# A graph attention layer in which the mask on the log counts moves from the counting rounds to the first head

## The edit

The mask is no longer applied by VectorE in the counting rounds; SyncE stores a round's logarithms as ScalarE leaves them. In the first head each tile's log counts are loaded unmasked, masked by VectorE in SBUF, used from there, and written back to DRAM by SyncE; the next tile's load into the same buffer waits for that write to land. The other heads load the masked rows. For this the first head is unrolled on SyncE and VectorE. In the counting rounds ScalarE takes a round's logarithm ahead of its other work of the round (splits of weights, the first layer norm). In the list of TensorE's items the turn of the bias rows stands after the first B product instead of before it. The products are the same.

```diff
--- before.py
+++ after.py
@@ -38,8 +38,6 @@
 KW = 2
 ROUNDS = NW // KW
 LOG_SLOTS = 6
-
-MASK_LAG = 4
 BLK = P // WIN
 SB = (N + BLK - 1) // BLK
 SBP = SB + SB % 2
@@ -107,8 +105,8 @@
         if h:
             items += [(("M", h, m), 12) for m in range(KT)]
         items += [(("uw", h, 0), 16)] + [(("A", h, m), 12) for m in range(KT)]
-        items += [(("vs", h, 0), 8), (("turn", h, 0), 2)] + ([(("dots", 0, 0), 1)] if h == 1 else [])
-        items += [(("B", h, 0), 12)]
+        items += [(("vs", h, 0), 8)] + ([(("dots", 0, 0), 1)] if h == 1 else [])
+        items += [(("B", h, 0), 12), (("turn", h, 0), 2)]
         if h == H - 1:
             items += [(("rows", 0, 0), 4), (("rows", 1, 0), 4)]
         items += [(("B", h, m), 12) for m in range(1, KT)]
@@ -240,7 +238,7 @@
         hot_free = [sem(f"hot_free{a}") for a in range(SLOTS)]
         win_keys = sem("win_keys")
         win_done = sem("win_done")
-        logs_done, logs_masked = sem("logs_done"), sem("logs_masked")
+        logs_done = sem("logs_done")
         ranges_ready = sem("ranges_ready")
         logs_stored = [sem(f"logs_stored{s}") for s in range(LOG_SLOTS)]
 
@@ -266,7 +264,7 @@
                              ).then_inc(stored[kind][m], 16)
 
             def store_logs(r):
-                sp.wait_ge(logs_masked, r + 1)
+                sp.wait_ge(logs_done, r + 1)
                 rows = dram["L"][r * KW * WIN:(r + 1) * KW * WIN, :].rearrange("(k d) (a c) -> (d a) k c", k=KW, a=BLK)
                 sp.dma_start(rows, logs[r % LOG_SLOTS][:, :, :]).then_inc(logs_stored[r % LOG_SLOTS], 16)
 
@@ -421,6 +419,12 @@
                 take(item)
             act.wait_ge(tiny_done, 1)
             for r in range(ROUNDS):
+                act.wait_ge(win_done, r + 1)
+                if r >= LOG_SLOTS:
+                    act.wait_ge(logs_stored[r % LOG_SLOTS], 16 * (r // LOG_SLOTS))
+                nc.scalar.activation(logs[r % LOG_SLOTS][:, :, :].rearrange("p k c -> p (k c)"),
+                                     wbank[r % 2][:, 0:KW * SB], ACT.Ln, bias=tiny[:, :], scale=COUNT_SCALE
+                                     ).then_inc(logs_done, 1)
                 for n, at in enumerate(HI_AT):
                     if at == r:
                         split_hi(n)
@@ -436,12 +440,6 @@
                     act.wait_ge(m_back, 16)
                     wait_last_use(act, loaded(KM, H - 1))
                     nc.scalar.copy(keep["m_hi"][:, :, :], keep["m_raw"][:, :, :]).then_inc(m_back_hi, 1)
-                act.wait_ge(win_done, r + 1)
-                if r >= LOG_SLOTS:
-                    act.wait_ge(logs_stored[r % LOG_SLOTS], 16 * (r // LOG_SLOTS))
-                nc.scalar.activation(logs[r % LOG_SLOTS][:, :, :].rearrange("p k c -> p (k c)"),
-                                     wbank[r % 2][:, 0:KW * SB], ACT.Ln, bias=tiny[:, :], scale=COUNT_SCALE
-                                     ).then_inc(logs_done, 1)
                 for item in WORK[r + 1]:
                     take(item)
 
@@ -609,18 +607,9 @@
                 nc.vector.scalar_tensor_tensor(out=nmr[:, :], in0=mv[:, :, 0], scalar=-1.0, in1=rstd[:, :],
                                                op0=ALU.mult, op1=ALU.mult).then_inc(norm_done, 1)
 
-            def mask(r):
-
-                dve.wait_ge(logs_done, r + 1)
-                place = logs[r % LOG_SLOTS][:, :, :]
-                nc.vector.scalar_tensor_tensor(out=place, in0=place, scalar=NONE_SCALE, in1=place,
-                                               op0=ALU.mult, op1=ALU.min).then_inc(logs_masked, 1)
-
             for r in range(ROUNDS):
                 for k in range(KW):
                     one_hots(KW * r + k)
-                if r >= MASK_LAG:
-                    mask(r - MASK_LAG)
                 if r == 0:
                     split_lo(4)
                     prepare_picks()
@@ -633,9 +622,6 @@
                     variances()
                 if r == SCALE_AT + 1:
                     scales()
-
-            for r in range(ROUNDS - MASK_LAG, ROUNDS):
-                mask(r)
 
             def turned_lo(t):
                 if t == 0:
@@ -847,7 +833,7 @@
         wps = [ctx.enter_context(nc.psum_tensor(f"wps{b}", [P, 512], F32)) for b in range(2)]
 
         m_in, a_in, logs_in, row_in, x_in = sem("m_in"), sem("a_in"), sem("logs_arrived"), sem("row_in2"), sem("x_in2")
-        logs_used = sem("logs_used")
+        logs_used, logs_masked, logs_back = sem("logs_used"), sem("logs_masked"), sem("logs_back")
         w_done = [sem(f"w_done{b}") for b in range(2)]
         w_free = [sem(f"w_free{b}") for b in range(2)]
         q_done, qt_hi, qt_lo, g_hi, g_lo = sem("q_done"), sem("qt_hi_done"), sem("qt_lo_done"), sem("g_hi_done"), sem("g_lo_done")
@@ -909,7 +895,17 @@
                 for k in range(NS):
                     send_blocks(sp, n, a, k, (0, 1))
 
-            with sp.Fori(0, H) as h:
+
+            load_logs(0, 0)
+            for t in range(NT):
+                sp.wait_ge(logs_masked, t + 1)
+                sp.dma_start(dram["L"][t * P:(t + 1) * P, 0:N], logs[:, :]).then_inc(logs_back, 16)
+                sp.wait_ge(logs_back, 16 * (t + 1))
+                if t + 1 < NT:
+                    load_logs(t + 1, t + 1)
+                to_columns(t, t % 2)
+
+            with sp.Fori(1, H) as h:
                 load_logs(0, NT * h)
                 with sp.Fori(0, NT // 2 - 1) as u:
                     n = NT * h + 2 * u
@@ -1297,11 +1293,20 @@
             dve.wait_ge(r_ready, 1)
             dve.wait_ge(p_padded, 1)
 
-            def start_head(h):
+            def mask(t):
+
+                dve.wait_ge(logs_in, 16 * t + 16)
+                nc.vector.scalar_tensor_tensor(out=logs[:, :], in0=logs[:, :], scalar=NONE_SCALE, in1=logs[:, :],
+                                               op0=ALU.mult, op1=ALU.min).then_inc(logs_masked, 1)
+                dve.wait_ge(logs_masked, t + 1)
+
+            def start_head(h, first=False):
                 n = NT * h
                 dve.wait_ge(a_hi_done, h + 1)
                 nc.vector.tensor_tensor(a_r[1][:, :, :], keep["a_raw"][:, :, :], a_r[0][:, :, :].bitcast(F32),
                                         ALU.subtract).then_inc(a_ready, 1)
+                if first:
+                    mask(0)
                 q_lo(0, n, 0)
                 q_lo(1, n + 1, 1)
                 for s in range(NT // 2):
@@ -1317,6 +1322,8 @@
                 for s in range(NT // 2 + 3, NT):
                     split_g(h, s)
                 split_pt(n, 0, 0)
+                if first:
+                    mask(1)
 
             def add_v(t):
 
@@ -1377,7 +1384,7 @@
                 extra()
                 split_pt(n, a, 0)
 
-            def last_two(h, extra=lambda: None):
+            def last_two(h, extra=lambda: None, first=False):
 
                 n = NT * h + NT - 2
                 row_max(n, 0)
@@ -1385,6 +1392,8 @@
                 for k in range(NS):
                     turn_blocks(n, k)
                 take_share(NT - 2, n, 0)
+                if first:
+                    mask(NT - 1)
                 row_max(n + 1, 1)
                 for k in range(NS):
 
@@ -1397,14 +1406,19 @@
                 take_share(NT - 1, n + 1, 1)
                 split_pt(n, 0, 1)
 
-            with dve.Fori(0, H - 1) as h:
-                start_head(h)
+            for h in range(H - 1):
+                start_head(h, h == 0)
                 n = NT * h
-                tile(1, n + 1, 1)
-                with dve.Fori(1, NT // 2 - 1) as u:
-                    for a in range(2):
-                        tile(2 * u + a, NT * h + 2 * u + a, a)
-                last_two(h)
+                if h == 0:
+                    for t in range(1, NT - 2):
+                        tile(t, t, t % 2)
+                        mask(t + 1)
+                else:
+                    tile(1, n + 1, 1)
+                    with dve.Fori(1, NT // 2 - 1) as u:
+                        for a in range(2):
+                            tile(2 * u + a, n + 2 * u + a, a)
+                last_two(h, first=h == 0)
                 n = NT * h + NT - 2
                 split_pt(n + 1, 1, 0)
                 split_pt(n + 1, 1, 1)
```

## What the kernel has to compute

```python
h = jnp.maximum(_layernorm(x, axis=-1), 0.0)          # x: 1250 x 512 float32, 41250 edges (src, dst)
q = (h @ Wq + bq).reshape(n, H, OUT_DIM)              # H = 4 heads of 512
k = (h @ Wk + bk).reshape(n, H, OUT_DIM)
v = (h @ Wv + bv).reshape(n, H, OUT_DIM)
alpha = jnp.einsum('ehc,ehc->eh', q[dst], k[src]) / np.sqrt(OUT_DIM)
amax = jax.ops.segment_max(alpha, dst, num_segments=n)
ex = jnp.exp(alpha - amax[dst])
attn = ex / jax.ops.segment_sum(ex, dst, num_segments=n)[dst]
agg = jax.ops.segment_sum(attn[:, :, None] * v[src], dst, num_segments=n).reshape(n, HC)
x_attn = agg + h @ Wskip + bskip
g = x_attn @ Wlin + blin + x_attn[:, :OUT_DIM]
out = x + gamma * (g - mean(g)) / jnp.sqrt(var(g) + 1e-05) + beta
```

## Where the time went without the edit

| what | before |
|---|---|
| time, median of 3 (lowest to highest) | 1042.33 us (1041.81 to 1043.93) |
| the profiled execution: its time, its span | 1043.95 us, 1042.2 us |
| PE busy in the span | 1025.2 us (98%) |
| DVE busy in the span | 562.6 us (54%) |
| ACT busy in the span | 321.4 us (31%) |
| mean granted TensorE clock | 0.993 |
| PE's longest wait for a logarithm (`wbank L782 <- ACT log_round L442`) | 2.3 us, once |
| loads of `logs_in` from DRAM | x40, 625.0 KB each, 3.8 us to landing (median) |

### Its profile

One profiled execution on the slowest core, in us unless ns is written; L12 is line 12 of the kernel. 1 busy time (PEld: TensorE's weight loads), 2 busy tenths in 40 slices (PEclk: granted clock), 3 DMA queues, 4 the chain that ended last, 5 costly groups with the idle time before them and its releaser, 6 DMA issues.

```text
span 1042.2 us, 15454 instructions
## 1 busy us (share of the span) xinstructions
PE 1025.2 (98%) x5178; PEld 829.5 (80%) x5178; DVE 562.6 (54%) x967; ACT 321.4 (31%) x460; POOL 55.9 (5%) x132
## 2 busy tenths in 40 slices
PE   8998999999999999999999999999999999999997
PEld 5676877777888888888888888888888888888886
DVE  6697977663125555622355545034555542366667
ACT  5434354431322222233222223322222232222342
POOL 1000000000000000000000000000000000050130
PEclk9998999999999999999999999999999999999999
DMA  8547463530114233311232333013332400343324
GB/s 308 191 152 249 140 193 102 145 98 6 41 43 133 85 96 80 108 38 40 84 106 85 89 92 82 0 65 115 99 91 84 118 6 0 119 129 100 99 78 146
DMA packets 76493, 105.07 MB, mean 101 GB/s; under 512 B 8303, under 2 KB 59753, under 8 KB 73126
## 3 DMA queue, kind: packets, MB, share of 16 engines
q1 hardware_dynamic: 51574, 81.31, 26.0%
q10 hardware_dynamic: 23184, 13.38, 4.9%
q0 software_dynamic: 1696, 9.90, 2.7%
HBM read 60.97 MB, written 17.38 MB: 75 GB/s over the span
## 4 chain that ended last, share of the span: by engine, by line
PE 83%; DVE 6%; DVEq 5%; issue 3%; DMA 2%; SPq 0%; ACT 0%; POOL 0%; ACTq 0%
PE wps L83 17%; PE wps L84 17%; PE wps L85 16%; PE sps L84 9%; PE sps L85 9%; PE sps L83 9%; DVEq L570 2%; DVEq L569 2%; DMA log_counts<-log_round 1%; PE wbank L792 1%; DVE hot_col L584 1%; PE prod L83 1%; DVE w_lo L467 1%; PE prod L84 1%; PE prod L85 1%
## 5 line engine op out<-in xcount | busy, mean ns | idle before, releaser
L84 PE MATMUL sps<-hT_lo,qt_hi 128*128 128x512 f32 (+1 forms) x480 | 168.8, 352 | 0.0
L85 PE MATMUL sps<-hT_hi,qt_lo 128*128 128x512 f32 (+1 forms) x480 | 168.4, 351 | 0.0
L83 PE MATMUL sps<-hT_hi,qt_hi 128*128 128x512 f32 (+1 forms) x480 | 168.2, 350 | 0.0
L83 PE MATMUL wps<-g_hi,pt_hi 128*128 128x512 f32 (+1 forms) x400 | 159.1, 398 | 0.9 <-DVE pt_lo L1229 0.9
L84 PE MATMUL wps<-g_lo,pt_hi 128*128 128x512 f32 (+1 forms) x400 | 156.5, 391 | 0.0
L85 PE MATMUL wps<-g_hi,pt_lo 128*128 128x512 f32 (+1 forms) x400 | 156.0, 390 | 0.0
L1201 DVE CUSTOM_DVE_ANT_0 sps<-sps,logs_in 128x1250 f32<-128x1250 f32 x40 | 58.7, 1468 | 151.6 <-PE sps L85 150.5
L1095 ACT CAST pt_hi<-by_col 128x640 fp32r<-128x640 f32 x80 | 57.8, 727 | 178.1 <-DMA by_col<-blocks 154.1
L1213 DVE STREAM_TRANSPOSE blocks<-probs 128x640 f32<-128x640 f32 x80 | 101.8, 1304 | 13.8 <-ACT probs L1080 12.5
L83 PEld LDWEIGHTS sps<-hT_hi,qt_hi 128*128 128x128 f32 x480 | 90.6, 189 | 14.4
L84 PEld LDWEIGHTS sps<-hT_lo,qt_hi 128*128 128x128 f32 x480 | 90.7, 189 | 14.0
(11 more groups left out here) (235 smaller groups left out, 1470.3 us busy)
## 6 DMA issues: line engine op xcount, KB each, us to landing
logs_in<-log_counts SPq DMA_DIRECT2D x40, 625.0 KB, 3.8
by_col<-blocks SPq DMA_DIRECT2D x160, 80.0 KB, 2.3
by_col<-blocks ACTq DMA_DIRECT2D x160, 80.0 KB, 2.5
log_counts<-log_round SPq DMA_DIRECT2D x40, 157.0 KB, 3.1
raw<-in_Wv SPq DMA_DIRECT2D x4, 1024.0 KB, 7.0
raw<-in_Ws SPq DMA_DIRECT2D x4, 1024.0 KB, 6.3
M_all<-m_out SPq DMA_DIRECT2D x16, 256.0 KB, 6.2
A_all<-o_a SPq DMA_DIRECT2D x16, 256.0 KB, 4.7
```

Of the source, the lines that this page charges most:

```text
L83: nc.tensor.matmul(out, l_hi, r_hi, start=start, stop=False, skip_group_check=True)
L84: nc.tensor.matmul(out, l_hi, r_lo, start=False, stop=False, skip_group_check=True)
L85: return nc.tensor.matmul(out, l_lo, r_hi, start=False, stop=stop, skip_group_check=True)
```

## On the chip

Change in run time: -0.43%.

| | before | after |
|---|---|---|
| median of 6 runs (lowest to highest) | 1043.14 us (1041.81 to 1044.48) | 1038.72 us (1036.89 to 1039.36) |
| the profiled execution: time, span | 1043.95, 1042.2 us | 1037.67, 1035.9 us |
| end of the last count (last `wbank<-zero`) | 216.1 us | 210.1 us |
| first row maximum | 309.4 us | 303.2 us |
| last row maximum | 1016.1 us | 1009.8 us |

The ratio is 0.9957, 95% interval 0.9945 to 0.997: faster by 0.43%, or 4.4 us between the medians. The two profiled executions are 6.3 us apart in time, so this pair overstates it. They show where the time came from: 6.0 us are gained when the last count ends, and from there to the last row maximum both take the same (800.0 and 799.7 us).

What follows compares the result with a forecast made beforehand. TensorE was taken to bound the kernel, busy 98% of the span. From 1042.3 us, 5.3 us (2.3 wait, 2.5 clock, 0.5 end of rounds) came off and 1.3 us for the first head went on: 1038.3 us, range 1035 to 1043 us.

Steps and rivals of the forecast that it cites:

- TensorE bounds the kernel, and what can be won lies before 100 us: Whole kernel: TensorE busy 98% of the span, with no idle time in the counting rounds from 100 us on.
- The wait was said to be the slot's: Counting rounds, 60 to 100 us: a masked slot's store took 10.94 us, the logarithm waited, PE lost 2.3 us.
- VectorE's masks were counted as worth nothing by themselves: Counting rounds: of VectorE's 18.9 us of masks only those before 100 us, about 4 us, can matter; no separate gain summed.
- 2.3 us of wait and 2.5 us of clock were counted as won: Before 100 us: PE's 2.3 us wait behind the logarithm goes, and 2.5 us of lost clock is won.
- 0.5 us were counted as won at the end of the rounds: End of the counting rounds: the last mask stands before the last store; moving it wins 0.5 us.
- 1.3 us were charged to the first head for its ten masks and the write back: First head: eight or nine masks hide in VectorE's waits; the last tile's mask and write back cost 1.3 us.
- The strongest way to the other side: Counting rounds: later weight splits make PE wait half a us in a dozen rounds, 1045 us; chance of slower 0.09.

## Looking back

### Why the prediction was right, and where its reason was wrong

**The main cause.** The gain comes from SyncE's queue. Before, SyncE's store of a round's logarithms waited for a mask that VectorE did four rounds later, and the loads of weights and of x behind it in SyncE's program were issued 11 to 12 us late. Two weight splits on ScalarE waited for them (4.33 and 0.61 us), the logarithm stood behind the splits, and TensorE behind the logarithm, 2.3 us; after the stop the granted clock was 0.63 and 0.68 in the next two stretches of 5 us, against 1.00 ahead of it. With the store issued four rounds later in SyncE's program, and nothing else changed, the kernel took 1038.56 us, ratio 0.9963 (0.9949 to 0.9977); the whole change has 0.9957 (0.9945 to 0.9970). In the traces the last count ends at 216.1, 215.1 and 215.2 us in the three kernels that issue Wk near 70 us, and between 209.9 and 212.5 us in the five that issue it by 59 us. The loads of Wk, Wq, Wv and x all moved together, so their shares are not shown apart. The Trainium skill, "DMA: Bandwidth & Descriptors", section "Rules for kernel authors", says to issue a DMA early and to wait on its semaphore late; the traces agree: with Wk issued 11.1 us earlier, no split on ScalarE waits for a load from 60 to 100 us. What kept the load from being early was the store ahead of it in the same program, which waited for its mask.

**TensorE bounds the kernel, and what can be won lies before 100 us.** Held. The 6.0 us of the profiled pair are all there when the last count ends. From 60 to 100 us PE went from 36.39 us of busy time at a clock of 0.91 to 40.00 us at 1.00.

**The wait was said to be the slot's: a late store, with two rounds of slack instead of six.** This is the step that failed. With nine slots instead of six a store had five rounds to land, and the kernel took 1043.08 us, ratio 1.0004 (0.9995 to 1.0013), with PE idle for 3.3 us from 60 to 100 us (3.6 before); and with only SyncE's order changed, so that a store still had two rounds, the gain came. What held the logarithm were the splits of the late weights. The chain of waits names one cause at each step, the one that ended last by its reckoning. Here it named the store, which landed at 85.16 us; the split behind the late weights ended at 86.09 us, and the chain had only the word "issue" and 0.79 us for that. The store was slow as well as late: 10.94 us to landing against a median of 3.1 us. It was issued 4.2 and 3.2 us behind the late loads of Wk and Wq (1024 KB each), while the DMA engines were busy throughout (share 1.04 to 1.06 from 70 to 85 us by the profile's count); that they slowed it is likely, not shown. The forecast wait did go, but because the loads came sooner. The reason would have led to the wrong repair: more slots, for nothing.

**VectorE's masks were counted as worth nothing by themselves.** Too low, as far as the runs tell. With the mask moved and a like amount of unused work put back on VectorE, the kernel took 1038.52 us against 1036.40 us without it, 2.1 us by the medians, with overlapping intervals (0.9945 to 0.9972 and 0.9926 to 0.9953). Part of it lies after 100 us, where the prediction saw nothing to win: from 140 to 180 us PE was busy for 38.11 us with that extra work and for 40.00 us without it (39.75 before).

**2.3 us of wait and 2.5 us of clock were counted as won.** The sizes were too small in the profiled pair: the stretch from 60 to 100 us gave back 3.6 us of idle time and 3.6 us of clock, 7.2 us.

**0.5 us were counted as won at the end of the rounds, where the last mask stood ahead of the last store.** Nothing came of it. From the last count to the first product of the next stage passed 7.06 us before (216.10 to 223.16) and 7.08 us after (210.10 to 217.18). The mask and the 3.37 us store were on the chain there, but the last B product and its copy on ScalarE end as late, and took their place: PE was idle for 0.37 us there before and for 0.38 us after.

**1.3 us were charged to the first head for its ten masks and the write back.** The stop is there, where it was said to be: the mask of the last tile took 1.45 us at 425.96 us, right ahead of its row maximum, and PE waited 0.8 us for a split tile a little later. Yet from the first to the last row maximum passed 706.7 us before and 706.6 us after, so no net loss shows. The other nine masks hid in VectorE's waits, and the write back of 625 KB per tile (3.2 us to landing, median) delayed nothing that can be seen.

**What was left out.** The later place of the bias rows' turn and the earlier place of the logarithm had no term in the sum. With the mask moved alone the kernel took 1036.40 us, with the logarithm first as well 1037.49 us, and with all three parts 1038.72 us. The intervals overlap; what the traces show is 1.3 us more waiting of PE from 30 to 50 us with the turn moved, since the first B product no longer covers the one-hots. That the logarithm's place costs anything is not shown.

**The strongest way to the other side.** With the logarithm ahead of them, late splits were to make PE wait in a dozen rounds, with 1045 us. They did not: with the logarithm first and nothing else changed the kernel took 1042.74 us, ratio 1.000, and in the whole change PE is busy for all of the 80 us from 60 to 140 us.

So the sum (4.8 us of wait and clock, 0.5 us at the end, less 1.3 us: 4.0 us) came near the measured 4.4 us partly by luck, since its errors went both ways: the stretch gave 7.2 us, of which the turn's place took 1.3 us and idle time ahead of 30 us another 0.9 us; the terms at the end and in the first head were nothing; and the pair that was profiled lay 6.3 us apart, not 4.4.

### What to carry to other kernels

An engine that issues transfers in program order must not have a wait for late work ahead of an early load: read the queue's time line, and compare where loads are issued with where they could be. When two releasers end within a microsecond, the chain names one of them; before a repair is chosen, look at the time line of the waiting engine for what it was doing, and try the cheaper cause alone. When several edits are made at once, run the strongest one alone: here it had the whole gain, with a median 2.3 us lower than that of the whole change, though the intervals overlap.

### What the runs showed of the hardware that was not expected

A stop of about the same length can have a different price in clock. From 30 to 40 us PE was idle for 2.3 us with the mask moved alone (the first two windows), and for 2.4 us with SyncE's order changed alone (the other two):

```profile
30.00:40.00 10.00, 7.66 (x43) 5.05 (x42) 6.61 (x20) 5.82 (x5) 0.44 (x2) 1.00 0.91 293
40.00:50.00 10.00, 9.81 (x43) 7.99 (x44) 6.01 (x10) 3.61 (x6) 0.42 (x2) 0.66 0.35 129
```

```profile
30.00:40.00 10.00, 7.59 (x43) 5.02 (x41) 6.61 (x19) 5.89 (x5) 0.44 (x2) 1.00 0.95 314
40.00:50.00 10.00, 9.04 (x62) 7.44 (x63) 5.48 (x10) 3.75 (x7) 0.59 (x3) 1.00 0.97 356
```

In the first the granted clock of the next 10 us was 0.66, in the second 1.00, and PE did 43 and 62 matmuls (of mixed shapes). The kernel with nine slots shows the same against the kernel before, whose program is the same in this stretch: from 30 to 60 us PE was idle for 3.55 us at a clock of 1.00, against 2.51 us at 0.94. In windows of 2.5 us the clock of before is 0.50 from 42.5 to 45 us and 1.00 from 47.5 us on, so it is the lower of the two levels, 1.2 GHz, for a few microseconds. The six runs of the kernel after have mean clocks from 0.995 to 0.998 over the span, and the two at 0.995 are the slowest (1039.05 and 1039.36 us). The Trainium skill, "TensorE: Matmul & The Clock Gate", section "What's actually happening", names these two levels and says that the number of matmuls at the lower one differs between runs of the same kernel. The traces agree with the levels, with 0.50 and 1.00; that this chance alone decides between the stops above is not shown. For a reader it means that one pair of profiles can be off by 2 us in a kernel like this (here 6.3 us, against 4.4 us between the medians), half of what the change is worth.
